# Routing in a graph and expert layer: the gate's matrix becomes the stationary side of the logit product

## What was changed

The product of a tile now has the gate's matrix (128 x 8 per half) stationary and moves the 128 columns of the turned tile; the logits come out as 8 partitions x 128 tokens, in PSUM bank 6 or 7. ScalarE copies them to SBUF (`keep`), and one small transpose per tile puts them back in the place in PSUM where VectorE reads them. The sum of the gate's matrix moves from bank 6 to bank 4.

```diff
--- before.py
+++ after.py
@@ -2065,6 +2065,7 @@
         gs = sb("gs", [P, EXPERTS])
         order = sb("order", [P, EXPERTS])
         XT = sb("XT1", [P, 4, 2, P])
+        LT = sb("LT1", [EXPERTS, 4, P])
         lmax, first, psum_, place, full = (sb(n, [P, TILES]) for n in ("lmax", "first", "psum_", "place", "full"))
         spare = carver(dev["SRC"][:, :].bitcast(F32))
         EXL, CU = spare("EXL", [P, TILES, EXPERTS]), spare("CU", [P, TILES, EXPERTS])
@@ -2079,6 +2080,7 @@
         x1_ready, own, record = sem("r_x1_ready"), sem("r_own"), sem("r_record")
         to_root, rooted = sem("g_to_root"), sem("g_rooted")
         turned, copied, lg_done, gate_sum = sem("g_turned"), sem("g_copied"), sem("lg_done"), sem("g_gate_sum")
+        gated, kept = sem("g_gated"), sem("g_kept")
         shifted, exped, hot, counted, put_ready, consts = (sem("t_" + n) for n in ("shifted", "exped", "hot", "counted", "put", "consts"))
         placed, written = [sem(f"d_placed{r}") for r in range(4)], sem("d_written")
         block = st.enter_context(nc.Block())
@@ -2143,7 +2145,7 @@
                     dve.wait_ge(consts, 4)
                     dve.wait_ge(loaded, 32)
                     dve.wait_ge(gate_sum, 1)
-                    own_.link(dve.tensor_scalar(gs[:, :], PS[:, 6, 0:EXPERTS], 0.5, None, ALU.mult))
+                    own_.link(dve.tensor_scalar(gs[:, :], PS[:, 4, 0:EXPERTS], 0.5, None, ALU.mult))
                 own_.link(dve.tensor_tensor(ta[:, s], bn[:, s, 1], bn[:, s, 4], ALU.subtract))
                 own_.link(dve.scalar_tensor_tensor(ta[:, s], ta[:, s], 0.25, ta[:, s], ALU.mult, ALU.mult))
                 own_.link(dve.tensor_tensor(va[:, s], bn[:, s, 2], bn[:, s, 5], ALU.add))
@@ -2210,8 +2212,14 @@
             def copy(t):
                 act.wait_ge(turned, t + 1)
                 if t > 3:
+                    act.wait_ge(gated, t - 3)
+                act.activation(XT[:, t % 4, :, :], PS[:, t % 2, 0:2 * P].rearrange("p (k q) -> p k q", k=2), ACT.Copy).then_inc(copied, 1)
+
+            def keep(t):
+                act.wait_ge(gated, t + 1)
+                if t > 3:
                     act.wait_ge(lg_done, t - 3)
-                act.activation(XT[:, t % 4, :, :], PS[:, t % 2, 0:2 * P].rearrange("p (k q) -> p k q", k=2), ACT.Copy).then_inc(copied, 1)
+                act.activation(LT[:, t % 4, :], PS[0:EXPERTS, 6 + t % 2, 0:P], ACT.Copy).then_inc(kept, 1)
 
             def root(g):
                 s = slice(AT[g], AT[g + 1])
@@ -2231,10 +2239,13 @@
             for g in range(len(PARTS)):
                 for t in range(AT[g], AT[g + 1]):
                     copy(t)
+                    if t > 0:
+                        keep(t - 1)
                     if t == AT[g + 1] - ROOT:
                         root(g)
                     if g > 0 and t == AT[g] + LEAD:
                         weights(g - 1)
+            keep(TILES - 1)
             weights(LASTG)
 
         @block.tensor
@@ -2247,12 +2258,19 @@
                     last = pe.transpose(PS[:, t % 2, k * P:(k + 1) * P], XR[:, t, D + k * P:D + (k + 1) * P], ident[:, :])
                 last.then_inc(turned, 1)
 
-            def product(t, g):
+            def product(t):
+                pe.wait_ge(copied, t + 1)
+                if t > 1:
+                    pe.wait_ge(kept, t - 1)
+                for k in range(2):
+                    last = pe.matmul(PS[0:EXPERTS, 6 + t % 2, 0:P], GW[:, k, :], XT[:, t % 4, k, :], start=k == 0, stop=k == 1)
+                last.then_inc(gated, 1)
+
+            def back(t):
+                g = next(g for g in range(len(PARTS)) if t < AT[g + 1])
                 at = (t - AT[g]) * EXPERTS
-                pe.wait_ge(copied, t + 1)
-                for k in range(2):
-                    last = pe.matmul(PS[:, 2 + g % 2, at:at + EXPERTS], XT[:, t % 4, k, :], GW[:, k, :], start=k == 0, stop=k == 1)
-                last.then_inc(lg_done, 1)
+                pe.wait_ge(kept, t + 1)
+                pe.transpose(PS[:, 2 + g % 2, at:at + EXPERTS], LT[:, t % 4, :], ident[0:EXPERTS, 0:EXPERTS]).then_inc(lg_done, 1)
 
             def count(g):
                 a, b, w = AT[g], AT[g + 1], PARTS[g]
@@ -2267,7 +2285,7 @@
 
             pe.wait_ge(loaded, 32)
             for k in range(2):
-                last = pe.matmul(PS[:, 6, 0:EXPERTS], ones[:, :], GW[:, k, :], start=k == 0, stop=k == 1)
+                last = pe.matmul(PS[:, 4, 0:EXPERTS], ones[:, :], GW[:, k, :], start=k == 0, stop=k == 1)
             last.then_inc(gate_sum, 1)
             pe.wait_ge(consts, 2)
             for g in range(len(PARTS)):
@@ -2275,10 +2293,14 @@
                 for t in range(a, b):
                     turn(t)
                     if t > 0:
-                        product(t - 1, g if t > a else g - 1)
+                        product(t - 1)
+                    if t > 1:
+                        back(t - 2)
                     if g > 0 and t == a + LEAD:
                         count(g - 1)
-            product(TILES - 1, LASTG)
+            product(TILES - 1)
+            back(TILES - 2)
+            back(TILES - 1)
             count(LASTG)
 
 
```

## The computation

```python
# x: 6250 tokens x 256, after a graph attention part and a linear attention part
h = (x - mean(x)) / sqrt(var(x) + 1e-5)
logits = h @ gate_w + gate_b                      # gate_w: 256 x 8 experts
probs = softmax(logits); idx = argmax(probs)      # one expert per token
one_hot = jax.nn.one_hot(idx, 8)
pos = (cumsum(one_hot, axis=0) * one_hot).sum(-1) - 1
kept = pos < 977                                  # an expert's capacity
buf = zeros((8, 977, 256)).at[idx, where(kept, pos, 977)].set(h, mode="drop")
hmid = relu(buf @ w1[e] + b1[e]); ybuf = hmid @ w2[e] + b2[e]
out = x + nan_to_num(ybuf[idx, min(pos, 976)] * (prob[idx] * kept))
```

## Where the time went without the edit

| | us |
|---|---|
| median of three runs | 3510.86 |
| lowest, highest | 3507.12, 3515.29 |
| the profiled execution's own time | 3506.84 |
| its span, first to last instruction | 3505.0 |
| TensorE matmul busy | 2552.0 (73%) |
| VectorE busy | 2335.0 (67%) |
| ScalarE busy | 1148.8 (33%) |
| GpSimd busy | 1820.0 (52%) |
| mean granted TensorE clock | 0.849 |

### Profiler output for the unedited kernel

The page is one execution under the profiler, slowest core; times in us unless marked ns, Lnnn a source line. Parts: engine busy times, 40 slices in busy tenths (PEclk is TensorE's granted clock), DMA queues, the critical chain, the costliest instruction groups (busy, mean ns, idle before and its releaser), DMA issues. The chain is left out here.

```text
span 3505.0 us, 46302 instructions
## 1 busy us (share of the span) xinstructions
PE 2552.0 (73%) x11245; PEld 1946.9 (56%) x11245; DVE 2335.0 (67%) x7089; ACT 1148.8 (33%) x4204; POOL 1820.0 (52%) x1892
## 2 busy tenths in 40 slices
PE   8577777777777777794677666566666657599998
PEld 6365555555555555683556554444455436476766
DVE  6787878788788777884565555456666667354535
ACT  5543444344434443341222110132232212333342
POOL 0356666666666666304666666666666664311111
PEclk9788989989889989897787787777777776699999
DMA  6566677666766676413555653644333343412120
GB/s 196 160 181 200 203 204 205 197 201 200 206 197 205 203 204 198 115 57 116 149 156 153 170 161 107 185 113 112 111 112 113 110 114 106 140 49 86 52 91 13
DMA packets 230864, 512.62 MB, mean 146 GB/s; under 512 B 49248, under 2 KB 116043, under 8 KB 230610
## 3 DMA queue, kind: packets, MB, share of 16 engines
q0 software_dynamic: 118128, 361.70, 36.3%
q1 hardware_dynamic: 97958, 134.64, 12.4%
q10 hardware_dynamic: 14524, 13.40, 1.1%
HBM read 463.94 MB, written 49.57 MB: 147 GB/s over the span
## 5 line engine op out<-in xcount | busy, mean ns | idle before, releaser
L1306 POOL DMA_INDIRECT weights<-table,SRC x880 | 844.4, 960 | 605.9 <-issue 236.5
L808 POOL DMA_INDIRECT w_G<-table,SRC x880 | 850.6, 967 | 522.4 <-issue 234.3
L910 PE MATMUL PS<-w_G,w_S 128*128 128x260 f32 x3520 | 942.7, 425 | 99.6 <-DVE ACC L986 58.9
L910 PEld LDWEIGHTS PS<-w_G,w_S 128*128 128x128 f32 x3520 | 718.4, 211 | 239.3 <-issue 102.6
L1485 PE MATMUL PS<-weights 128*128 128x257 f32 x1760 | 591.8, 484 | 50.5 <-issue 29.0
L1680 DVE TENSOR_TENSOR ACC<-ACC,PS 128x257 f32 x464 | 196.2, 423 | 468.4 <-remote 270.8
L1485 PEld LDWEIGHTS PS<-weights 128*128 128x128 f32 x1760 | 398.8, 245 | 134.8 <-issue 60.3
L986 DVE TENSOR_TENSOR ACC<-ACC,PS 128x520 f32 x464 | 320.1, 690 | 230.6 <-remote 124.9
L841 ACT ACTIVATE w_G<-w_G 128x64 f32<-128x64 f32 x1760 | 444.3, 335 | 7.1
L979 DVE TENSOR_TENSOR w_G<-w_G,PS 128x512 f32<-128x512 f32 x660 | 431.9, 682 | 8.2 <-ACT ACC L847 7.6
L1325 ACT ACTIVATE w_PW<-w_Z 128x4 f32<-128x4 f32 x220 | 45.2, 205 | 936.1 <-DVE w_Z L1665 723.6
(11 more groups left out here) (323 smaller groups left out, 3317.8 us busy)
## 6 DMA issues: line engine op xcount, KB each, us to landing
w_DR<-rows SPq DMA_DIRECT2D x146, 384.0 KB
weights<-in_L_ffn_w SPq DMA_DIRECT2D x16, 1024.0 KB, 7.8
w_G<-table,SRC POOLq DMA_INDIRECT x880
weights<-table,SRC POOLq DMA_INDIRECT x880
table<-ACC SPq DMA_DIRECT2D x49, 260.0 KB
xbuf<-XR SPq DMA_DIRECT2D x8, 1040.0 KB
XR<-xbuf SPq DMA_DIRECT2D x7, 1040.0 KB, 5.5
table<-row ACTq DMA_DIRECT2D x49, 129.0 KB, 2.1
```

The lines of the kernel that those rows point to most:

```text
L808: pool.indirect_dma_start(G[:, r, b, :], None, table, IndexOn(ap=SRC[:, n * B + b:n * B + b + 1], axis=0)).then_inc(fetched[r], 16)
L910: last = pe.matmul(PS[:, 2 * at + a, 0:W // layer.banks], lhsT, rhs, start=b == slots[0], stop=b == slots[-1])
L1306: pool.indirect_dma_start(G[:, r, b, :], None, table, IndexOn(ap=SRC[:, n * B + b:n * B + b + 1], axis=0)).then_inc(fetched[r], 16)
```

## Timing with the edit

Run time stayed within half a per cent, up by 0.22%.

| | us |
|---|---|
| before, median of 19 runs (lowest, highest) | 3509.64 (3502.31, 3515.29) |
| after, median of 19 runs (lowest, highest) | 3517.20 (3508.90, 3524.08) |
| ratio after to before, 95% interval | 1.0022, 1.0015 to 1.0030 |
| span of the profiled execution, before and after | 3505.0 and 3515.6 |

What follows compares the result with a forecast made beforehand. With the clock raised, VectorE was taken to bound the routing stage: 2 us saved on waits, perhaps 1 on the halt, 1 lost to the copy chain, about 2 us off 3510.9, so 3509 us, range 3499 to 3522.

Steps and rivals of the forecast that it cites:

- the streaming columns raise the clock: In the routing stage, moving 128 columns could bring TensorE's clock from 1.2 to 2.4 GHz, halving a tile's time.
- a tile takes about 1.56 us at 1.2 GHz and 0.8 at 2.4: TensorE's time per routing-stage tile: turns 0.46, product 0.92, transpose back 0.18 us at 1.2 GHz; half at 2.4 GHz.
- VectorE then sets the end of the stage: In the routing stage TensorE's faster tile undercuts VectorE's 0.72 us plus group work; 2 us saved on VectorE's waits.
- the longer chain of copies costs 1 us: In the routing stage, ScalarE gets 49 small copies; the longer chain loses 1 us.
- The strongest way to the other side: Routing stage: clock stays 1.2 GHz, TensorE limits, some 12 of 19 us show, 3523 us; chance of over 0.2% slower 0.27.
- The halt: ScalarE's 6.64 us halt before the fifth group's places in the routing stage; could shift either way, perhaps 1 us saved.

## Afterwards

### Why the prediction was wrong

The forecast was 3509 us, about 2 us faster, with 3499 to 3522 as the range. The kernel took 3517.2 us against 3509.6 of its own base, 0.22% slower (interval 0.15 to 0.30%). The time lies in the range; the direction is wrong. Of the chances, 0.27 was for slower by over 0.2%, where the median lies, and 0.43 for within 0.2%, which the interval doesn't rule out.

**The main cause** of the 7.6 us is TensorE's longer time per tile, from one tile's turn (its transposes) to the next one's. The change adds work to TensorE for every tile, and puts the logits one TensorE pass and one ScalarE copy further back; VectorE, which feeds the scatters, then waits for both. TensorE's time per tile is 1.77 us at the 1.2 GHz level, against 1.17 to 1.18 before, and only where the clock is 2.4 GHz is it a little less, 1.06. Taking that time away while keeping every added copy, transpose and wait (the product in bf16, 1.13 us per tile) took the whole loss away: 3510.05 us against 3510.41, although the clock was 0.50 there over the same 60 us that had 0.81 in the changed kernel. Adding nothing but matmuls to the old kernel, 1.73 us per tile, cost 9.8 us. Keeping the old product and the added chain, at 1.47 us per tile, cost 6.5 us. So the longer time per tile is needed for the loss and is enough for one; at 1.47 us the chain seems to decide how much it costs (below). In the trace the loss is in VectorE's waits: up to the scatters of the fourth of the six groups (14 tiles) they were 1.10 + 2.46 + 2.93 = 6.5 us after and 1.77 before, a difference of 4.7; those scatters began 5.0 us later, and those of the fifth group and the last scatter of all 6.5.

**How it came in the profiled execution** is a matter of one stretch. At the turn of the last but one tile of that group the kernel after was only 1.0 us behind (2981.36 - 2937.17 = 44.2 against 2978.29 - 2935.08 = 43.2). Just after it ScalarE was late, with idle of 1.19 and 1.07 us that its inputs don't explain, the table for the square root was loaded 4.1 us later than before (from the start of the stage, 48.4 against 44.3 us), the clock fell, and the last logits came at 1.77 us per pass. So a part of the 5.0 us in this one execution is idle that the profile doesn't explain. The kernel with the bf16 product had idle of the same kind there (0.82 and 1.18 us) and its fourth group came only 1.0 us later.

**That the streaming columns raise the clock** was right in kind and wrong in extent. The clock over 60 us of the stage rose from 0.50 to 0.81, with 1.00 from 2960 to 2980 us. At 2985.0 us it fell, after TensorE had paused for 0.98 us behind ScalarE; whether that pause was the reason isn't shown, for a pause of 1.01 us that ended at 2966.01 us left the clock at 1.00. From 2988 to 3008 us the clock was 0.50, and there lie the last logits of the group of 14 and most of the next group's tiles. The forecast took the level as one choice for the whole stage; it was both.

**That a tile takes about 1.56 us at 1.2 GHz and 0.8 at 2.4** was mis-sized. It took 1.77 and 1.06. The turns with their gap took 0.62 (2998.28 to 2998.90), the product 0.95 and the transpose back 0.20. The forecast had 0.46, 0.92 and 0.18, in all 0.21 us too little per tile. A part is gaps: before, the next weight load ran under the last matmul; now there stand 0.33 us without a load before the product's loads and 0.42 before the small transpose's. Adding the small transpose alone to the old kernel raised its tile from 1.17 to 1.47 us, 0.30 and not 0.18. At the high level half of 1.56 was expected; 1.06 is 0.6 of 1.77.

**That VectorE then sets the end of the stage,** with 2 us to be saved on its waits for logits, is the step that failed. The waits did not shrink from 2.7 us; the profile names 5.1 us of them after, 3.2 us more stand in a row that it leaves unnamed, and 4.4 us for ScalarE's square root are new. In the kernel before VectorE did set the pace, with little to spare: at 1.17 us per tile it waited those 2.7 us for logits in all. That little can be won there was read as if little could be lost, too. With only extra matmuls in the old kernel, 1.73 us per tile, and nothing of the change, the time rose by 9.8 us. That the limit is TensorE's rate and not only the moment of asking is supported, but not shown, by giving VectorE two more tiles to do before it asks: its waits for logits were still 6.8 us, but the clock was lower in that execution (0.66 against 0.81 over 60 us of the stage), and by its whole time, 0.12% above the kernel before, a gain can't be ruled out.

**That the longer chain of copies costs 1 us** fits only a fast TensorE. With the bf16 product the whole chain moved the fourth group's scatters by 1.0 us. With the old product and the whole chain (1.47 us per tile) they came 5.6 us later and the kernel took 6.5 us more (interval 1.0011 to 1.0029 as a ratio), whereas the same 1.47 us without the chain gave 2.0 and 1.9 us (0.9996 to 1.0015). The two intervals overlap a little. A reading that fits: each added step waits for TensorE's next pass, so its price is in passes, and ScalarE's square root stands in line behind copies that wait for TensorE as well (VectorE had no wait for it before and one of 2.46 us after, in the fourth group). The runs show the size of the two together; that this is how they combine was argued, not isolated.

**The strongest way to the other side** was that the clock stays low because only eight columns of weights are stationary, that TensorE becomes the limit, and that 12 us show, 3523 us. A low clock came about for part of the stage, TensorE did become the limit, and the loss was 7.6 us. The reason given doesn't hold as it stands: with the same eight columns the clock was 1.00 from 2957.7 to 2985.0 us.

**The halt** near the fifth group, idle of 5 us and more that no input explains, was forecast to give perhaps 1 us. Before, VectorE stood for 8.66 us with its counts ready. After, its waits in that group were 0.76 + 5.30 + 3.79 = 9.9 us, but 0.76 us is for the square root and 3.2 us of the 5.30 is a wait for logits that came at 1.77 us per tile; 2.1 + 3.79 = 5.9 us are left for the halt. So by this one execution the halt gave 2.8 us back, and TensorE's time took more than that. Its cause is open; from 3001 to 3012 us, around the halt of the kernel before, no packet moved on an instruction queue, so the profile doesn't show a late fetch of the program. It limits what can be concluded: the kernel before with a bf16 product (0.72 us per tile) had its fourth group's scatters 1.8 us earlier and took 3.7 us more, with a wait of 14.88 us for the last group; so in this kernel an earlier fourth group isn't worth its full time at the end, and the small differences between whole times, above all those under 4 us, mix the cause with the halt. Asking later in the kernel before shows how large that can be: the fourth group came 1.0 us earlier, and the kernel took 9.2 us more, with a wait of 16.5 us for the last group.

**Outside the stage.** Of the 10.6 us between the two profiled spans, 2.1 lie ahead of the stage, in unchanged code; six other kernels with the same code there, on one chip, started the stage between 2934.9 and 2939.4 us, so it is scatter. In the expert stage 2.0 us more went by (469.4 us from the first row load to the end, 467.4 before). That length was either 467.3 to 467.7 or 469.4 to 470.0 us in all ten profiled kernels, whatever was in them. It isn't counted as the change's.

### What to carry to other kernels

Before moving columns to the side that streams, price a tile on TensorE at both clock levels with the gaps between small operations in it, and compare it with the time in which the other engine really hands over tiles: an engine that waits only 2.7 us for TensorE says that little can be won, not that TensorE has room. The same operations ran here at both clock levels within one stage, so a higher granted clock is not a state to plan on. A handoff through ScalarE cost little here while TensorE was quick and, as far as the runs show, several us when it wasn't, so the two have to be priced together.

### What the runs showed that was not expected

- A matmul in flight all the time doesn't give the high clock. From 2988 to 3008 us TensorE's matmuls are busy 20.00 of 20 us at a clock of 0.50, moving 128 columns through eight columns of weights; in the kernel before, a stage with full weights was busy 19.03 of 20 us at 1.00. The width of the weights alone doesn't explain it: from 2957.7 to 2985.0 us the same operations, eight columns and all, ran at 1.00 with TensorE busy only 21.51 of 27.3 us. What decides wasn't tried.
- The mean of one weight load follows its columns more than its rows. These are groups by line of the kernel after (busy us, mean ns, then idle before):

```profile
L2266 PEld LDWEIGHTS PS<-XT,GW 128*8 128x8 f32 x196 | 15.6, 99 | 26.2 <-issue 11.7 <-ACT XT L2216 10.3
L2258 PEld LDWEIGHTS PS<-ident,XR 128*128 128x128 f32 x98 | 11.7, 166 | 5.2 <-DVE XR L2125 4.0 <-issue 0.3
L2273 PEld LDWEIGHTS PS<-ident,LT 8*128 8x128 f32 x49 | 7.4, 151 | 20.5 <-issue 14.0 <-ACT LT L2222 6.5
```

  A load of 8 rows by 128 columns took 151 ns and one of 128 by 128 took 166 (136 and 140 ns from 2957.7 to 2985.0 us, at a clock of 1.00). The Trainium skill, "TensorE: Matmul & The Clock Gate", section "LDWEIGHTS (loading the stationary operand)", says that the columns set the time and the rows don't; this trace agrees for these two, within 10%. The time did not fall in proportion to the columns, though: a load of 128 rows by 8 columns still took 99 ns. So the transpose back of a block of eight rows wasn't a small one on TensorE.
- Halts of some 4 to 17 us near the end of the stage, from about tile 42 on, in every version, mostly with idle that ends by "remote" or "issue". They moved between the fifth and the last group when the stage's timing changed. The profile doesn't say what ended them.
